# The first two steps of a fused attention and feed-forward kernel, rebuilt

## The chip, the cores and the metric

The program runs on one core of one Trainium2 chip. The metric is the device time of one execution in microseconds (us), the median of several runs. The engines are TensorE (PE; its weight loads are PEld), VectorE (DVE), ScalarE (ACT), GpSimd (POOL) and SyncE (SP). A name with a q behind it (SPq, ACTq) is the engine's queue of instructions that issue transfers or handle semaphores.

## The reference, cut to what matters

```python
# x, ctx: (16, 256, 512); w_gate, w_up: (2048, 512); w_down: (512, 2048), all float32
q = heads(layernorm(x));  k = v = heads(ctx)            # 16 heads of 32
scores = q @ k.T * 32 ** -0.5, causally masked
x = x + softmax(scores) @ v
y = layernorm(x)
x = x + (silu(y @ w_gate.T) * (y @ w_up.T)) @ w_down.T
```

## The kernel before, in words

Every product is computed to float32 accuracy from two or three rounded parts: a value is split into a high part (a rounded copy, on ACT) and a low part (the rest, by a subtraction on VectorE or GpSimd), and three products (high by high, low by high, high by low) are summed in PSUM. A step of the feed-forward part has 16 h tiles (128 of the 2048 hidden values each). Each takes 12 gate and 12 up products, and each pair of h tiles forms a group whose down products (6 for each y tile of 128 tokens) are added to x. With 4 y tiles in hand these are 576 products of 512 columns; with 2 y tiles 384 of 256 columns and 96 of 512, 480 in all.

The 16 batches go through steps. FIRST has one batch (16 heads, ticks 16 to 31) and no feed-forward. SECOND does the attention of a pair of batches (32 heads, ticks 0 to 31) and the feed-forward of FIRST's 2 y tiles. Six MIDDLE steps and LAST_HEADS do attention and 4 y tiles of feed-forward. LAST does the feed-forward of the last 2 y tiles and no attention. A step has 38 ticks of three parts. FIRST's ticks 32 to 35 are run interleaved with SECOND's ticks 0 to 3, so SECOND's own ticks with products are 4 to 37.

Every engine's order is written out by the same function of tick and part, `at(i, t, part, step)`. A tick handles one head: scores (`scores`, L671, or for FIRST four heads at once in `group_scores`, L654), masking on VectorE (L891), exponentials on ACT (L1040). One tick later the probabilities are turned (L691), copied by ACT (L1080) and split by VectorE (L911), three ticks later multiplied with the values (L709) and reduced by VectorE (`collect_head`, L926). After four heads VectorE takes reciprocals (L933), and GpSimd, or for a batch's last group VectorE, scales and adds them to x (`add_heads`, L438 and L444). `part_of` (L147) puts `MM_TICK` products, 15 here, in each tick. So with 480 products ticks 4 to 35 of SECOND hold products and 36 and 37 none.

q and k of four heads come as a fill: TensorE turns them into turn_ps (L650), ACT (L1053) and VectorE (L898) write the high and low parts into the one buffer `split`, and 12 transfers of 64 KB (`fill_from`, L424) put them into `stacks` so that 96 partitions hold one head's parts. Six are issued by SP (j of 0 and 1) and six by ACT (j of 2 and 3); ACT may write `split` again when the previous fill has landed. In FIRST the parts are used where they are (`direct`), without transfers.

The tail of a step normalizes the new x: bn_stats over 512 columns of each y tile (L858), aggregation (L865), y_var (L867), y_rstd by GpSimd (L1183), y_in (L876, one buffer for all tiles), transposes (L723), yt_hi by ACT (L1069), yt_lo by VectorE (L904). The dictionaries TAIL, TAIL_SECOND and TAIL_FIRST say at which tick and part each comes. The next step's products wait for the last yt_lo.

FIRST also brings in the weights. 24 pieces of 512 KB are loaded by ACT (`load_piece`, L1034) into 6 buffers (memory used for other things later) and rounded into `gu_hi` and `dn_hi`, the even ones by ACT (L1120), the odd by GpSimd (L1221), three pieces in two ticks (`pieces_at`). A buffer's next load is issued when its piece is rounded. In SECOND GpSimd computes the low parts of the weights (`gu_lo` L1210, `dn_lo` L1216) one tile ahead of their use from pieces that SP loads again, and SP stores them to HBM (L480, L484), from where later steps read them. After each down group VectorE adds the sum of each y tile to x (`add_down`, L960). `load_batch` (SP, L448) brings the next x and context for q and k when the previous ones have been turned and split; the second one is asked for at tick 24, 8 ticks before its use. During FIRST `keep_busy` (L633) puts extra products on PE at parts 0 and 2.

Of the kernel before, what the change touches and what calls it, by code (L numbers as in the profile page):

```python
# [36 lines left out]
P = 128  # L37
HEADS, HD = 16, 32
EPS = 1e-5
# [11 lines left out]
MM_TICK = {4: 15, 2: 15}  # L51
# [28 lines left out]
Tail = namedtuple("Tail", "stats moments norm turned split")  # L80
# [12 lines left out]
W_BUFFERS = 6  # L93
GU_LO, DN_LO = 3, 2
PIECES_READ = 33
GU_LO_MADE, DN_LO_MADE, LO_KEPT = (32, 1), (35, 2), 34
# [39 lines left out]
def build(nc, x, ctx, gu_w, dn_w, out):  # L136
# [33 lines left out]
    with ExitStack() as stack:  # L170
# [39 lines left out]
        in_stats, y_stats = sb("in_stats", [P, 2, 6]), sb("y_stats", [P, 2, 6])  # L210
# [12 lines left out]
        first_y_ps = (None, None, *down_ps)  # L223
# [10 lines left out]
        w_loaded = [sem(f"w_loaded{n}") for n in range(W_BUFFERS)]  # L234
# [22 lines left out]
        w_hi_done = [sem("w_hi_even_done"), sem("w_hi_odd_done")]  # L257
# [33 lines left out]
        def stack_count(i, g):  # L291

            return STACK_INC * (FILLS // 2 * (i - 1) + g // 2 + 1)

        def direct(i, g):


            return isinstance(i, int) and i == 0 and g < FILLS

        def split_into(i, g):  # L300

            return stacks[:, g % 2, 0:2].rearrange("p h q n -> p (h q) n") if direct(i, g) else split[:]

        def batch(i, b):

            return 2 * i + b - 1

# [8 lines left out]
        def sums(i, k, tile, step):  # L316

            before = 0 if isinstance(i, int) and i == 1 else groups * (T_PAIR * (i - 1) - T_PAIR // 2)
            return before + len(step.fed) * k + tile - step.fed[0]

# [33 lines left out]

        def y_bank(tile, step):

            return (first_y_ps if step is FIRST else y_ps)[tile]
# [18 lines left out]
        assert len(w_buffers) == W_BUFFERS  # L376

        made_early = {18: 0, 19: h_tiles, W_BUFFERS * 4 - 1: 1}
        others = [n for n in range(pieces) if n not in made_early.values()]
        order_read = [made_early[n] if n in made_early else others.pop(0) for n in range(pieces)]  # L380

# [27 lines left out]

        def hi_weights(n):  # L410
# [10 lines left out]
        def fill_from(engine, i, g, j):  # L421

            for r, parts in enumerate((slice(0, 3, 2), slice(0, 4, 3), slice(1, 3, 1))):
                engine.dma_start(stacks[HD * r:HD * r + HD, g % 2, j, :, :].bitcast(F32),  # L424
                                 split[HD * j:HD * j + HD, parts, :].bitcast(F32)).then_inc(stack_loaded[g % 2][j], 16)
# [21 lines left out]
        def _(sp):  # L447
            def load_batch(i, b):  # L448
# [9 lines left out]
                sp.dma_start(ctx_in[:], row(ctx_batch, n)).then_inc(ctx_loaded, 16)  # L458

# [855 lines left out]
```

## Time and profile before

| what | us |
|---|---|
| median of 3 runs (1366.69 to 1371.48) | 1367.64 |
| the profiled execution | 1367.81 |
| its span | 1365.8 |
| PE busy / VectorE / ACT / GpSimd | 1308.3 / 897.5 / 583.6 / 415.2 |
| VectorE's additions of down sums (L960), 249 of 0.684 | 170.1 |
| mean transfer rate, GB/s | 190 |

A busy time counts an engine's own instructions; issuing transfers and waiting on semaphores is not in it. The ends of matmuls are modelled, so that a PE shown busy need not be at its peak. The page cuts the span into 40 slices of 34.1 us. The chain of work that ended last is followed back from the last instruction, at each step to what released it; PE has 86% of it.

### The profile page before, as it was taken

What the parts mean: (1) busy time and instruction counts of PE and PEld (TensorE: products, weight loads), DVE (VectorE), ACT (ScalarE), POOL (GpSimd) and SP (SyncE); (2) the same over time, 40 slices, a digit from 0 to 9 for tenths busy, and PEclk for the clock granted to TensorE, in tenths of its full rate; (3) what the DMA queues carried; (4) which work ended last, traced back from release to release, by engine and by line L of the source; (5) the groups of instructions that cost most, each with busy time, mean ns of one, the idle gap of its engine ahead of it and who ended that gap; (6) DMA issues with size and microseconds to landing.
All of it is one profiled execution on the core that took longest, in us unless ns stands there. A gap on an engine that the chain in (4) does not pass through costs nothing.

```text
span 1365.8 us, 23420 instructions
## 1 busy us (share of the span) xinstructions
PE 1308.3 (96%) x7678; PEld 1064.9 (78%) x7678; DVE 897.5 (66%) x2482; ACT 583.6 (43%) x1229; POOL 415.2 (30%) x397
## 2 busy tenths in 40 slices
PE   6598889999999999999999999999999999999998
PEld 3388777878788877888778877788788877778898
DVE  5666766777676766777667776777667675653433
ACT  6545435443444434554255434454245443431111
POOL 4458642233223322233123322232222331211111
PEclk9789999999999999999999999999999999999999
DMA  8688869787696957978497766879488784842353
GB/s 305 205 265 284 276 210 226 178 188 171 177 210 169 218 136 191 222 165 210 138 237 176 189 159 184 219 159 220 130 217 201 169 221 129 192 131 93 111 201 136
DMA packets 271574, 260.05 MB, mean 190 GB/s; under 512 B 183264, under 2 KB 213984, under 8 KB 271456
## 3 DMA queue, kind: packets, MB, share of 16 engines
q1 hardware_dynamic: 243040, 222.37, 62.2%
q10 hardware_dynamic: 28416, 36.20, 9.7%
q8 instruction: 63, 1.03, 0.3%
q14 instruction: 55, 0.45, 0.1%
HBM read 149.42 MB, written 20.97 MB: 125 GB/s over the span
## 4 chain that ended last, share of the span: by engine, by line
PE 86%; DVE 5%; POOL 2%; issue 2%; DMA 2%; ACTq 2%; ACT 2%; DVEq 0%; POOLq 0%; SPq 0%
PE gate_ps L775 25%; PE up_ps L775 24%; PE down_ps L754 24%; PE pv_ps L709 5%; PE score_ps L680 4%; PE turn_ps L650 2%; ACTq L424 1%; DMA x_in<-x_dram 1%; DVE x_pairs L960 1%; DMA stacks<-split 1%; PE pt_ps L691 1%; DVE y_in L876 1%; ACT probs L1040 1%; POOL gu_lo L1210 1%; PE up_ps L754 0%
## 5 line engine op out<-in xcount | busy, mean ns | idle before, releaser
L1203 POOL TENSOR_TENSOR h_lo<-h_full,h_hi 128x512 fp32r<-128x512 f32 (+1 forms) x144 | 170.4, 1183 | 518.8 <-ACT h_hi L1116 518.8
L1040 ACT ACTIVATE probs<-probs,neg_max 128x128 f32<-128x128 f32 (+1 forms) x512 | 208.7, 449 | 189.4 <-DVE neg_max L891 183.6
L1116 ACT ACTIVATE h_hi<-h_full 128x512 fp32r<-128x512 f32 (+1 forms) x144 | 84.2, 585 | 342.3 <-DVE h_full L950 338.2
L960 DVE TENSOR_TENSOR x_pairs<-x_pairs,down_ps 128x512 f32<-128x512 f32 x249 | 170.1, 684 | 83.2 <-PE down_ps L754 82.6
L775 PE MATMUL gate_ps<-yt_hi,gu_hi 128*128 128x512 f32 (+1 forms) x576 | 215.9, 375 | 8.3 <-DVE h_full L942 6.0
L775 PE MATMUL gate_ps<-yt_hi,gu_lo 128*128 128x512 f32 (+1 forms) x576 | 219.0, 380 | 0.0
L775 PE MATMUL up_ps<-yt_hi,gu_lo 128*128 128x512 f32 (+1 forms) x576 | 218.9, 380 | 0.0
L775 PE MATMUL gate_ps<-yt_lo,gu_hi 128*128 128x512 f32 (+1 forms) x576 | 213.1, 370 | 0.0
L775 PE MATMUL up_ps<-yt_hi,gu_hi 128*128 128x512 f32 (+1 forms) x576 | 212.9, 370 | 0.0
L775 PE MATMUL up_ps<-yt_lo,gu_hi 128*128 128x512 f32 (+1 forms) x576 | 212.3, 368 | 0.0
L891 DVE CUSTOM_DVE_ANT_0 probs<-score_ps,mask 128x128 f32<-128x128 f32 x480 | 152.1, 354 | 80.3 <-PE score_ps L680 78.7
L754 PE MATMUL down_ps<-dn_hi,h_hi 128*128 128x512 f32 x498 | 199.1, 400 | 4.4 <-ACT h_hi L1116 3.7
L754 PE MATMUL down_ps<-dn_hi,h_lo 128*128 128x512 f32 x498 | 201.4, 405 | 0.0
L754 PE MATMUL down_ps<-dn_lo,h_hi 128*128 128x512 f32 x498 | 196.2, 394 | 0.0
L915 DVE SCALAR_TENSOR_TENSOR p_parts<-probs,p_parts 128x384 f16<-128x384 f32 x208 | 126.8, 610 | 51.0 <-ACT p_parts L1087 48.6
L942 DVE SCALAR_TENSOR_TENSOR h_full<-h_full,gate_ps 128x512 f32<-128x512 f32 (+1 forms) x144 | 90.2, 626 | 81.6 <-ACT h_full L1112 81.6
L926 DVE TENSOR_REDUCE heads_out<-pv_ps 128x66 f32<-128x198 f32 x256 | 92.5, 361 | 61.9 <-PE pv_ps L709 59.9
L775 PEld LDWEIGHTS gate_ps<-yt_hi,gu_hi 128*128 128x128 f32 x576 | 109.6, 190 | 25.8 <-DVE h_full L942 10.9
L709 PEld LDWEIGHTS pv_ps<-v_parts,pt 128*128 128x128 f16 x1536 | 80.3, 99 | 57.9 <-issue 56.3
L775 PEld LDWEIGHTS up_ps<-yt_lo,gu_hi 128*128 128x128 f32 x576 | 109.0, 189 | 16.9
L775 PEld LDWEIGHTS gate_ps<-yt_lo,gu_hi 128*128 128x128 f32 x576 | 109.4, 190 | 15.4
L775 PEld LDWEIGHTS gate_ps<-yt_hi,gu_lo 128*128 128x128 f32 x576 | 109.3, 190 | 15.5
(105 smaller groups left out, 1977.1 us busy)
## 6 DMA issues: line engine op xcount, KB each, us to landing
gu_lo<-gu_lo_dram SPq DMA_DIRECT2D x128, 512.0 KB, 4.6
dn_lo<-dn_lo_dram SPq DMA_DIRECT2D x64, 512.0 KB, 4.0
stacks<-split SPq DMA_DIRECT2D x360, 64.0 KB, 2.5
stacks<-split ACTq DMA_DIRECT2D x360, 64.0 KB, 3.1
x_in<-x_dram SPq DMA_DIRECT2D x16, 512.0 KB, 4.7
ctx_in<-ctx_dram SPq DMA_DIRECT2D x16, 512.0 KB, 5.8
gu_lo_dram<-gu_lo SPq DMA_DIRECT2D x16, 512.0 KB, 5.2
out_dram<-x_pairs SPq DMA_DIRECT2D x32, 256.0 KB, 4.4
```

Source lines behind the costliest of these rows:

```text
L680: mm = pe.matmul(score_ps[:, tile * 2 * P:(tile + 1) * 2 * P], s[:, 0, tile * P:(tile + 1) * P], s[:, 1, :], start=True, stop=True)
L709: mm = pe.matmul(pv_ps[:, tile * 3 * VP:(tile + 1) * 3 * VP], pt[:, heads(i, t) % PT, 3 * part + b], v_parts[:, keys, t % HEADS].rearrange ...
L754: mm = pe.matmul(down_bank(a, b, step)[:], (h_lo if term == 1 else h_hi)[:, hh, b * P:(b + 1) * P], dn_lo[:, dn_lo_buffer(i, a), hh] if te ...
L775: mm = pe.matmul((gate_ps, up_ps)[u][:, columns(step)], gu_lo[:, gu_lo_buffer(i, a), u, k] if term == 2 else gu_hi[:, a, u, k], (yt_lo if ...
L891: dve.tensor_tensor_reduce(probs[:, t % 2, lo:hi], scored[:, tile * 2 * P:tile * 2 * P + hi - lo], mask[:, m:], -SCALE, -NEG, ALU.add, ALU ...
L915: dve.scalar_tensor_tensor(out=p_parts[:, heads(i, t) % PT, 1, :], in0=probs[:, t % 2], scalar=P_SCALE, in1=p_parts[:, heads(i, t) % PT, 0 ...
L926: dve.tensor_reduce(heads_out[:, n % 2, :, t % 4, :], pv_ps[:, 0:6 * VP].rearrange("p (q a v) -> p q v a", q=2, a=3), AX.X, ALU.add).then_ ...
L942: dve.scalar_tensor_tensor(out=hf, in0=hf, scalar=1.0, in1=gate_ps[:, columns(step)], op0=ALU.add, op1=ALU.mult).then_inc(gate_free, 1)
L960: dve.tensor_tensor(x, x, down_bank(k, tile, step)[:], ALU.add).then_inc(down_free, 1)
L1040: act.activation(p, p, ACT.Exp, bias=neg_max[:, t % 2, tile:tile + 1], scale=-1.0).then_inc(exp_done, 1)
L1116: act.activation(h_hi[:, j % per, columns(step)], h_full[:, j % 2, columns(step)], ACT.Copy).then_inc(h_hi_done, 1)
L1203: pool.tensor_tensor(h_lo[:, j % per, columns(step)], h_full[:, j % 2, columns(step)], h_hi[:, j % per, columns(step)].bitcast(F32), ALU.s ...
```

## The change

- Weight pieces are loaded by SP instead of ACT, the first five at the very start, into 5 buffers; the last piece has a sixth one, in `attended(0)`. ACT rounds every fourth piece (6), GpSimd the others (18).
- The batch that SECOND's heads 0 to 15 need is loaded at tick 21 of FIRST: x into that sixth buffer, context into the room of `p_parts` (unused so early). `x_in` is written from it when the last group of the batch before has been turned.
- SECOND's first group of four heads is used directly, as in FIRST, with scores in gate_ps, up_ps and the two down_ps; FIRST's y tiles are turned in score_ps and turn_ps instead of the two down_ps.
- In SECOND odd groups are split into `gu_lo[:, 2]` and even ones into `split`, and ACT waits for the fill before the last. The copies of j = 2 are issued by SP there, two ticks after the fill.
- The statistics of y are taken by groups of four heads, two bn_stats of 128 columns each after a group is added, and aggregated over four; y_var is computed by scalar_tensor_tensor. y_in has a second buffer for odd tiles. The ticks and parts of the tails move.
- With 2 y tiles (SECOND, LAST) the down sums of all 8 groups stay in PSUM, and VectorE adds once for each tile; before, 16 times.
- 14 products a tick instead of 15 with 2 y tiles; ticks 4 to 37 of SECOND then hold products, the last one 18.
- Two `keep_busy` more in each part of ticks 32 to 34 of FIRST.

```diff
-MM_TICK = {4: 15, 2: 15}
+MM_TICK = {4: 15, 2: 14}
...
-TAIL = Tail({(21, 0): (0,), (21, 1): (1,), (34, 1): (2,), (34, 2): (3,)}, {(22, 0): 0, (34, 2): 1},
-            {(30, 1): 0, (32, 1): 1, (35, 0): 2, (35, 2): 3}, {(31, 0): 0, (33, 0): 1, (35, 2): 2, (36, 1): 3},
+TAIL = Tail({(22, 0): 0, (34, 1): 1},
+            {(30, 1): 0, (32, 1): 1, (35, 0): 2, (35, 1): 3}, {(31, 0): 0, (33, 0): 1, (36, 0): 2, (36, 1): 3},
             {(36, 2): 0, (37, 0): 1, (37, 1): 2, (37, 2): 3})
...
-TAIL_FIRST = Tail({(34, 1): (2, 3)}, {(34, 1): 1}, {(34, 2): 2, (35, 0): 3}, {(35, 0): 2, (35, 1): 3},
-                  {(35, 0): 2, (35, 2): 3})
+TAIL_FIRST = Tail({(34, 1): 1}, {(34, 2): 2, (35, 0): 3}, {(35, 0): 2, (35, 1): 3}, {(35, 0): 2, (35, 1): 3})
...
-W_BUFFERS = 6
+W_BUFFERS = 5
+BATCH_1_READ = 21
...
-        first_y_ps = (None, None, *down_ps)
+        first_y_ps = (None, None, score_ps, turn_ps)
...
-            return isinstance(i, int) and i == 0 and g < FILLS
+            return i == 0 or (i, g) == (1, 0)
+        def split_buffer(i, g):
+            if i == 1 and g % 2 == 1:
+                return gu_lo[:, 2].rearrange("p u k n -> p (u k n)").rearrange("p (a n) -> p a n", a=4)
+            return split[:]
...
+        def owner_of(n):
+            return 0 if n % 4 == 0 else 1
...
                 if filled_at(i, t - 2, step) is not None:
                     fill_from(sp, i, filled_at(i, t - 2, step), 1)
+                    if step is SECOND:
+                        fill_from(sp, i, filled_at(i, t - 2, step), 2)
...
             load_batch(0, 1)
-            load_x(0, FIRST)
+            for n in range(W_BUFFERS):
+                load_piece(n)
+                if n == 1:
+                    load_x(0, FIRST)
             for t in ticks_of(FIRST):
                 attention(0, t, FIRST)
+                for n in pieces_at(t - 1):
+                    if n + W_BUFFERS < pieces:
+                        load_piece(n + W_BUFFERS)
+                if t == BATCH_1_READ:
+                    load_batch_1()
...
-                                   start=(c == 0), stop=(c == 3 * per - 1))
+                                   start=(c == 0 and (a == 0 or len(step.fed) == T_PAIR)),
+                                   stop=(c == 3 * per - 1 and (a == groups - 1 or len(step.fed) == T_PAIR)))
...
+                if step is FIRST and H_PAIR <= t < H_PAIR + OVERLAP - 1:
+                    keep_busy()
+                    keep_busy()
...
-            def y_stats_of(i, tile):
-                if tile % 2 == 0:
-                    dve.wait_ge(x_att_added, fills(i, 2 * tile + 4))
-                dve.bn_stats(y_stats[:, tile % 2, :], attended(i)[:, tile, :]).then_inc(y_stats_done, 1)
+            def y_stats_of(i, g):
+                dve.wait_ge(x_att_added, fills(i, g) + 1)
+                for n in range(2):
+                    dve.bn_stats(y_stats[:, n, g % 4, :], attended(i)[:, 2 * (g // 4) + n, (g % 4) * P:(g % 4 + 1) * P]
+                                 ).then_inc(y_stats_done, 1)
...
             def add_down(i, k, tile, step):
-                n = sums(i, k, tile, step)
-                dve.wait_ge(down_done, n + 1)
-                if k:
-                    dve.wait_ge(down_free, 2 + n - len(step.fed) + 1)
+                if k < groups - 1 and len(step.fed) == 2:
+                    return
+                dve.wait_ge(down_done, sums(i, k, tile, step) + 1)
...
-                elif not direct(i, g - 1):
-                    for j in range(4):
-                        act.wait_ge(stack_loaded[(g - 1) % 2][j], stack_count(i, g - 1))
+                else:
+                    before = g - 2 if i == 1 else g - 1
+                    if (i, before) != (1, -1) and not direct(i, before):
+                        for j in range(4):
+                            act.wait_ge(stack_loaded[before % 2][j], stack_count(i, before))
...
-                if part == 2 and filled_at(i, t - 1, step) is not None:
+                if part == 2 and filled_at(i, t - 1, step) is not None and step is not SECOND:
                     fill_stack(i, filled_at(i, t - 1, step))
```

## Rows read from the trace of the kernel before

**Rows 1.** The page's 40 slices: PE busy, in tenths.
```profile
PE   6598889999999999999999999999999999999998
```
**Rows 2.** Stretches: start:end, length, busy us by engine, PEclk, DMA share, GB/s.
```profile
11.10:28.60 17.50, 12.49 (x123) 8.18 (x123) 10.57 (x45) 15.07 (x30) 8.15 (x9) 0.90 0.87 311
11.10:75.57 64.47, 39.25 (x329) 27.66 (x330) 40.24 (x143) 41.13 (x85) 30.88 (x30) 0.78 0.77 261
75.57:80.70 5.13, 5.13 (x27) 5.07 (x28) 2.39 (x8) 1.79 (x5) 0.98 (x1) 0.50 0.73 269
80.70:186.00 105.30, 93.69 (x782) 86.47 (x782) 76.05 (x243) 48.26 (x124) 77.24 (x58) 1.00 0.82 261
186.00:198.98 12.98, 8.46 (x49) 6.92 (x48) 8.62 (x20) 3.52 (x7) 2.59 (x4) 0.87 0.54 189
198.98:357.73 158.75, 157.71 (x881) 126.37 (x882) 111.19 (x307) 70.99 (x147) 43.34 (x42) 1.00 0.78 184
1293.90:1361.90 68.00, 68.00 (x481) 63.85 (x479) 23.79 (x47) 12.82 (x32) 11.74 (x16) 1.00 0.50 171
```
**Rows 3.** Waits, whole run: total us, times, longest us.
```profile
PE pt_ps L691 <- DVE pt L911: 13.2, 10, 6.4
PE down_ps L723 <- DVE y_in L876: 6.4, 2, 5.5
PE pt_ps L723 <- DVE y_in L876: 5.6, 6, 0.9
PE down_ps L754 <- ACT h_hi L1116: 3.7, 1, 3.7
```
**Rows 4.** Chain of waits in the second step: start us, us, what.
```profile
87.73 0.33 PE pt_ps L691 x3
88.06 0.27 PE pv_ps L709 x6
...
89.58 0.24 PE score_ps L680 x2
89.82 0.44 PE turn_ps L650 x4
```
**Rows 5.** The same view up to the first product.
```profile
30.56 8.88 DMA x_in<-x_dram
...
57.32 4.67 POOL gu_lo L1210 x2
...
70.00 1.29 DVE y_in L876
...
71.34 1.12 PE down_ps L723 x4
...
73.52 0.79 ACT probs L1040 x2
```
**Rows 6.** First step: a GpSimd cast (busy us, mean ns), ACT's issues (min/median/max ns).
```profile
L1221 POOL CAST gu_hi<-x_pairs 128x1024 fp32r<-128x1024 f32 x5 | 5.1, 1037 | 0.0
...
L1034 ACTq DMA_DIRECT2D x_pairs<-gu_dram x7: 334/453/1302, 6.4 to 48.5; - x7
```
**Rows 7.** Timeline of VectorE, tail of the first step: start us, us.
```profile
64.75 1.29 DVE L858 BATCH_NORM_STATS2 y_stats<-x_pairs 128x6 f32<-128x512 f32 x2
```
**Rows 8.** Second step, 75.57 to 186: groups (busy us, mean ns | idle before), ACT's issues.
```profile
L960 DVE TENSOR_TENSOR x_pairs<-x_pairs,down_ps 128x512 f32<-128x512 f32 x14 | 9.5, 681 | 1.0 <-PE down_ps L754 1.0
...
L1053 ACT ACTIVATE split<-turn_ps 128x512 fp32r<-128x512 f32 x7 | 4.2, 596 | 12.6 <-DMA stacks<-split 12.6
...
L424 ACTq DMA_DIRECT2D stacks<-split x42: 607/626/1752, 83.3 to 175.5; - x42
```
**Rows 9.** Timeline at y_var (start us, us); SP's waits from 75.57 to 186.
```profile
142.60 2.42 DVE L867 TENSOR_SCALAR y_var<-y_moments 128x2 f32<-128x2 f32 x1
142.61 2.38 POOL L1210 TENSOR_TENSOR gu_lo<-gu_raw,gu_hi 128x1024 fp32r<-128x1024 f32 x1
...
SPq L480 <- POOL gu_lo L1210: 43.2, 14, 6.7
```

More of the change, by code:

```diff
@@ L319, in sums, with adds @@
             return before + len(step.fed) * k + tile - step.fed[0]
+        def adds(i, k, tile, step):
+            if len(step.fed) == 2:
+                before = 0 if i == 1 else 2 + groups * T_PAIR * (pairs - 1)
+                return before + tile - step.fed[0]
+            return 2 + groups * T_PAIR * (i - 2) + T_PAIR * k + tile
         def row(array, i):
@@ L353, in gates_ended, with y_buffer @@
             return [a for kind, a, _ in ends[step.fed].get(before, []) if kind == "gate"]
+        def y_buffer(step, tile):
+            if tile % 2 == 0:
+                return y_in[:]
+            return h_full[:, 1] if step is FIRST else v_rest[:].rearrange("p t h d -> p (t h d)")
         def y_bank(tile, step):
@@ L548, in attention @@
                     load_batch(i, 1)
-                if t == 24 and step.batches == 2:
+                if t == 24 and step.batches == 2 and step is not FIRST:
                     load_batch(i, 2)
@@ L589, in store @@
                 for tile in step.fed:
-                    sp.wait_ge(down_free, 2 + sums(i, groups - 1, tile, step) + 1)
+                    sp.wait_ge(down_free, 2 + adds(i, groups - 1, tile, step) + 1)
                     sp.sem_inc(sp_passed, 1)
@@ L718, in turn_y @@
                 pe.wait_ge(y_normed, tokens(i, tile) + 1)
+                if step is FIRST and tile == 3:
+                    pe.wait_ge(turn_lo_done, fills(1, 1) + 1)
                 if tile == 0:
@@ L723, in turn_y @@
                     mm = pe.transpose(y_bank(tile, step)[:, k * P:(k + 1) * P],
[L724 removed]
+                                      y_buffer(step, tile)[:, k * P:(k + 1) * P], ident[:])
                 mm.then_inc(y_turned, 1)
@@ L782, in at @@
                 if part == 0 and t in step.heads:
-                    if step is not FIRST:
+                    if not direct(i, t // 4):
                         scores(i, t)
@@ L872, in y_norm @@
                     dve.wait_ge(y_rstd_done, batch(i, tile // 2) + 1)
-                if tile != step.y_tiles[0]:
-                    dve.wait_ge(y_turned, tokens(i, tile))
-                dve.tensor_scalar(y_in[:], attended(i)[:, tile, :], y_moments[:, tile, 0:1],
+                elif step is FIRST:
+                    for owner in range(2):
+                        dve.wait_ge(w_hi_done[owner], rounded_by(owner))
+                if tile >= 2 and tile - 2 in step.y_tiles:
+                    dve.wait_ge(y_turned, tokens(i, tile - 1))
+                if tile == 1:
+                    dve.wait_ge(v_ready, 2 * batch(i, 2) + 1 if step.batches == 2 else 2 * batch(i, 0) + 2)
+                dve.tensor_scalar(y_buffer(step, tile), attended(i)[:, tile, :], y_moments[:, tile, 0:1],
                                   y_rstd[:, tile:tile + 1], ALU.subtract, ALU.mult).then_inc(y_normed, 1)
@@ L887, in mask_scores @@
                 dve.sem_inc(dve_passed, 1)
-                scored = first_score_ps[t % 4] if step is FIRST else score_ps
+                scored = first_score_ps[t % 4] if direct(i, t // 4) else score_ps
                 for tile, (lo, hi, m) in enumerate(((0, P, P), (P, 3 * P, 0))):
@@ L979, in at @@
                     input_norm(i, INPUT_NORM[t, part])
-                for tile in tail(step).stats.get((t, part), ()):
-                    if tile in step.y_tiles:
-                        y_stats_of(i, tile)
+                if part == 2 and t % 4 == 0 and t - 8 in step.heads and not ends_batch_last(step, t // 4 - 2):
+                    y_stats_of(i, t // 4 - 2)
                 if 2 * tail(step).moments.get((t, part), T_PAIR) in step.y_tiles:
```

134 lines of the change are left out of this document (86 added, 48 removed).

## The prediction

> **What bounds the kernel now.** I read the page's 40 slices first. TensorE (PE) is busy 9 tenths from slice 7 to the end; only the first six, some 200 us, show 5 to 8 [rows 1]. The stages give the sizes [rows 2]. A middle step takes 158.75 us with PE busy for 157.71. The last step does 480 products and nothing else, in 68.0 us. But 11.1 to 75.57 (first step and start of the second, before any product) holds 39.25 us of PE work in 64.47, and the second step from its first product (75.57 to 198.98, 123.4 us) does the same 480 products plus 28 heads. PE starved: at 75.57 it is granted 0.50, the lower of its two levels (1.2 against 2.4 GHz), after waits of up to 6.4 and 5.5 us [rows 3].
>
> What the second step must cost on PE comes from the pieces of the chain in a stretch where PE leads [rows 4]: scores 0.24 us, turning probabilities 0.33, values 0.27, turning q, k or y 0.44. So 28 × 0.24 + 29 × 0.33 + 31 × 0.27 + 11 × 0.44 = 29.5 us, with the 68.0 a floor of 97.5 (estimate). The second step is 26 us above it. The change aims at these 26 and at the 64 ahead of them.
>
> **The first step.** Ticks are read from the starts of the score groups: tick 16 at 11.1, 24 at 28.6, 32 at 56.6.
> Up to tick 32. SP could ask for the next input batch only at 30.56, and it came 8.88 us later [rows 5]; VectorE stands for it, and PE behind VectorE up to 6.4 us [rows 3]. The change loads it at tick 21 into memory that is free: gone. ACT was busy 15.07 of 17.5 us in ticks 16 to 23 [rows 2] without its queue's time, 24 weight issues of some 0.33 to 0.45 [rows 6]: there ACT was the bound, at 2.19 us a tick. It now casts 6 pieces instead of 12 and issues none; GpSimd casts 18 at 1.04 [rows 6], 1.2 us a tick for 0.8, with 8.15 of 17.5 busy before. SP takes the issues. So the transfers come next: by tick 31 they must bring 24 × 0.524 MB of weights, 2.1 of two batches and 0.5 of x, 15.2 MB. At the 311 GB/s of the first eight ticks that is 49 us, at full share (311 / 0.87) 43, from a start near 2; at 2.19 a tick alone tick 32 would stand at 46. I take 50, in the transfers' favour, as one buffer fewer is in flight: 6.6 saved, bounds 2 and 10.
> From tick 32 to the first product, 18.97 us now. (a) The second step's first stack goes direct, so 12 of 24 copies fall away, six of them issues of 0.62 us on ACT; the two ticks and the collecting, 6.5 us, go at 2.19 a tick: 1.3 saved. (b) Two statistics of 128 columns for two of 512 (1.29 us [rows 7]): 0.8, bounds 0.7 and 1.0. (c) The second y_in, 1.29 [rows 5], has its own buffer and runs beside the first transposes: 1.2. (d) Transposes twice 1.12 at the lower level [rows 5]; at the upper about half: 1.0, bounds 0 and 1.1. (e) Between them and the first copy of y PE and ACT first do a head's probabilities (0.79 of it in [rows 5]), 1.9 us in all, because those were late too: 1.9, bounds 0 and 1.9. Sum 6.2, bounds 2.5 and 6.7. What covers GpSimd: two gu_lo, 4.67 us from the last cast [rows 5], end near tick 32 + 5.5, and y_rstd is wanted at + 7. Under 2 us to spare; if casts end later this delays y. The 18 extra warming products stand in PE's idle time.
> First product: 75.6 − 6.6 − 6.2 = 62.8.
>
> **The second step.**
> Clock: 5.13 us from 75.57 at the lower level [rows 2] become half: 2.5, bounds 0 and 2.5.
> End: the last two ticks hold no products now; of 12.98 us PE is busy 8.46 [rows 2], its wait of 3.7 for ACT's h_hi included [rows 3], which stood behind VectorE's statistics. At 14 a tick 480 products fill all 34 ticks (the last has 18), so each y tile has some 2 us of cover a tick: 4.5, bounds 1 and 4.5.
> Middle: 26 − 2.5 − 4.5 leaves 19 us over some 30 ticks. What stands ahead of it [rows 8]: ACT issues 42 copies at 0.626 (26 us), of which half go to SP; ACT waits 12.6 us until the stack copies have left the one split buffer, which a second buffer removes; 14 additions of 0.68 (9.5 us) leave VectorE, since sums stay in PSUM. They overlap one another. Behind them stand GpSimd (busy 77.24 of 105.3 us) and the transfers (share 0.82 [rows 2]); a pace a tenth faster takes both to 0.8 and 0.9. I take half, 9.4, bounds 0 and 17.
> Sum: 123.4 − 16.4 = 107.0 us.
> The price on SP: 21 more issues of 0.6 us, behind waits for gu_lo of 43.2 us in all, the longest 6.7 [rows 9]. A copy for head 4g+2 is issued at tick 4g−2: four ticks, 12 us of cover. Gone, it would cost the lateness once a group.
>
> **The middle steps.** Each loses 0.9 us where PE reaches the y transposes before y_in is written, 5.6 in six steps [rows 3]. The statistics now end one short instruction after the last heads, the norm comes a part of a tick earlier and the transposes five products later: 5.0 saved, bounds 5.6 and 3 lost. VectorE pays 16 short statistics (estimate 4.0 us, at 0.25) for four of 0.65 (2.6), beside 111 busy of 159. The last step keeps its time: the additions it loses lay beside products.
>
> **Sum.** 12.8 + 16.4 + 5.0 = 34.2 us. The profiled execution took 1367.8 us, 0.2 above the median, with a span of 1365.8. Forecast: 1334 us (1333.6).
>
> Of the moved issues the Trainium skill says (DMA: Bandwidth & Descriptors, section Issuing engines are not separate DMA queues) that starting transfers from several engines saves only the sequencer's issue time, usually small beside the transfer. By that rule the middle term would be near its bound of 0 and the sum 1343; the issue time in the rows, 26 us of ACT, is not small here.
>
> **Rivals.**
> A. The middle of the second step does not shrink: GpSimd's chain (gu_lo, h_lo, dn_lo, each behind a product or a store) or the transfers take over. For: GpSimd works 73% there. Against: none of PE's longest waits names it [rows 3]. 9.4 is lost: 1343.
> B. The first step stays with the transfers, five buffers in flight at some 300 GB/s, and gu_lo ends late: first product near 71 with half the lower level kept. 1333.6 + 8.2 + 1.3 = 1343. Against: weights start to come 4 us earlier.
> C. GpSimd and VectorE hold each other. y_var, an operation on two columns, took 2.42 us once, as long as the gu_lo of 2.38 that started with it [rows 9]. If each of six more casts holds one VectorE instruction for its 1.04 us, 6 us: 1340. The Trainium skill has this contention for the SBUF interfaces that the two share (GPSIMD Engine Reference, Key points).
> D. Slower: SP's queue becomes the bound of the second step. It carries nine stack issues a group (5.5 us of 12), any of which may stand behind a gu_lo wait; PE then waits once for each of seven groups. It decides from 34 / 7 = 5 us a group on. At the longest wait, 6.7, and one issue, 7.3 us, it is 51 − 34 = 17 slower: 1385. Against: the 12 us of cover.
> E. New waits eat the gain: two y tiles now sit in turn_ps and score_ps and hold back the second step's third group until y_lo is written, and the casts run late. Within 0.5%: 1365.
>
> **Numbers.** Forecast 0.60, A 0.15, B 0.11, C 0.07, D 0.03, E 0.04. What can be told from no change is 0.5%, 6.8 us. Low end: the best bounds together, 3.4 + 0.5 + 7.6 + 0.6 = 12 below, 1321; I give 1320. High end: A and B together, 1352. Outside is what is left of D, E and mixtures. Faster 0.93, same 0.04, slower 0.03.
>
> **What would show it.** In the changed profile: tick 32 near 50; first gate product near 63 with the clock at the upper level; second step 107 us to the next; no wait of ACT for stacks; no y_in wait in middle steps, 158.75 down to 157.9. A first product after 68, a second step over 115 us or a middle step over 159 makes its part wrong; the same total from other parts would be luck.

## The result and the profile after

The changed kernel takes 1356.26 us (median of 7 runs, 1352.88 to 1360.6), the kernel before beside it 1366.69 (7 runs): ratio 0.9915, 95% interval 0.9888 to 0.9942. In a second series, label e0_changed below, it was 1356.37 against 1368.43, ratio 0.9916 (0.9903 to 0.9929). The medians differ by 10.4 and 12.1 us, and both ratios say 11.5 us. So the gain is some 11.5 us, not 34, and the time lies above the range of 1320 to 1352.

One thing has to be known to read single profiles: the changed kernel's runs differ, and the longer ones have the lower mean granted clock. The seven of the first series go from 1352.9 us at 0.993 to 1360.6 at 0.985, about 1 us for each 0.001. The profiled run shown here, 1352.9, is one of the two shortest; the profiled run of e0_changed took 1356.7 (span 1354.7) and stands beside it in the table.

The stretches of the changed kernel (start:end, length, busy us of each engine, PEclk, DMA share, GB/s), to be read against [rows 2]:

```profile
11.20:52.17 40.97, 26.85 (x265) 17.50 (x269) 27.85 (x110) 27.50 (x61) 24.50 (x27) 0.92 0.78 290
52.17:70.23 18.06, 11.22 (x94) 8.51 (x95) 14.69 (x43) 7.67 (x18) 12.08 (x9) 0.81 0.59 187
70.23:178.00 107.77, 96.43 (x809) 90.07 (x807) 75.28 (x258) 51.41 (x130) 77.12 (x60) 0.98 0.85 272
178.00:189.83 11.83, 7.10 (x46) 6.11 (x47) 6.44 (x10) 2.19 (x5) 3.58 (x3) 1.00 0.52 178
70.23:189.83 119.60, 103.53 (x855) 96.18 (x854) 81.72 (x267) 53.61 (x135) 80.70 (x62) 0.99 0.82 263
189.83:347.60 157.77, 157.37 (x883) 126.21 (x882) 112.26 (x320) 71.75 (x148) 43.44 (x42) 1.00 0.77 187
1278.90:1346.90 68.00, 68.00 (x482) 63.91 (x480) 14.17 (x33) 12.81 (x32) 11.74 (x16) 1.00 0.50 171
```

The first score group of the second step starts tick 32, at 52.17. The first product stands at 70.23; the next step's first, which bounds the second step as in the prediction, at 189.83. What lies behind it is the middle steps and the end.

| us | before | forecast | changed, shown | e0_changed |
|---|---|---|---|---|
| tick 32 | 56.6 | 50.0 | 52.2 | 53.4 |
| tick 32 to first product | 19.0 | 12.8 | 18.1 | 17.7 |
| second step | 123.4 | 107.0 | 119.6 | 123.7 |
| from there to the end of the span | 1166.8 | 1161.8 | 1161.1 | 1159.8 |
| span | 1365.8 | 1331.6 | 1350.9 | 1354.7 |

The last term came as forecast. The other two hold the miss. PE's waits, whole run (total us, times, longest), beside [rows 3]:

```profile
PE turn_ps L746 <- DVE x_in L959: 7.9, 3, 4.3
PE score_ps L824 <- DVE y_in L994: 5.4, 1, 5.4
PE pt_ps L789 <- ACT probs L1149: 5.2, 7, 1.3
PE pt_ps L789 <- DVE pt L1029: 4.5, 5, 1.4
PE gate_ps L878 <- POOL gu_lo L1318: 3.7, 3, 1.7
PE pt_ps L824 <- DVE y_in L994: 2.7, 1, 2.7
```

The six waits of middle steps for y_in (5.6 us) are gone, and so is the 6.4 us wait for the second batch. The tail's wait for y_in stays, 5.4 us instead of 5.5. New are single waits for x_in and for a y_in near the end of the second step (2.7), and GpSimd's gu_lo is named. Why VectorE is late with x_in is seen one engine further, on GpSimd's timeline (start us, us, the idle time before in brackets):

```profile
35.74 1.04 POOL L1329 CAST gu_hi<-x_pairs 128x1024 fp32r<-128x1024 f32 x1 [4.51 <-DMA x_pairs<-gu_dram]
...
39.40 1.04 POOL L1329 CAST dn_hi<-gu_raw 128x1024 fp32r<-128x1024 f32 x1
40.40 0.71 POOL L1283 TENSOR_TENSOR in_rstd<-in_var,minus_half 128x2 f32<-128x2 f32 x1
```

GpSimd stood 4.51 us for a weight piece, and the small in_rstd of batch 1, which every later head needs, stands behind three casts, this one the first of them.

The second step's chain of waits (start us, us, what) is the largest change against [rows 4]:

```profile
102.20 2.12 POOL dn_lo L1324
...
104.53 1.16 POOL v_parts L1306
105.69 0.69 POOL h_lo L1311
106.38 2.34 POOL gu_lo L1318
108.72 0.59 POOL heads_out L496
...
109.50 0.57 issue
110.07 0.74 POOL h_lo L1311
110.81 1.92 POOL gu_lo L1318
112.72 3.17 issue
...
115.93 2.40 POOL dn_lo L1324
```

For 16 us the chain names no engine but GpSimd. In 3.17 us of it ("issue") GpSimd was idle: its own timeline has a wait of 2.77 us for a down product there, ahead of the dn_lo at 115.93. So it is a chain of dependent operations, with an idle stretch in it. The waits of ACT for stacks, 12.6 us in [rows 8], are gone.

The third thing is how VectorE and GpSimd stand beside each other in the tail, ahead of the first product:

```profile
57.77 2.35 POOL L1318 TENSOR_TENSOR gu_lo<-x_pairs,gu_hi 128x1024 fp32r<-128x1024 f32 x1
...
62.93 1.12 POOL L1300 TENSOR_TENSOR v_rest<-p_parts,v_parts 128x512 f32<-128x512 f32 x1
64.01 2.53 POOL L1324 TENSOR_TENSOR dn_lo<-dn_raw,dn_hi 128x1024 fp32r<-128x1024 f32 x1
```
```profile
58.88 1.52 DVE L496 TENSOR_TENSOR heads_out<-heads_out,quotient 128x256 f32<-128x256 f32 x1
...
63.00 1.34 DVE L994 TENSOR_SCALAR y_in<-x_pairs,y_moments,y_rstd 128x512 f32<-128x512 f32 x1 [0.81 <-POOL y_rstd L1288]
64.26 0.55 DVE L1029 SCALAR_TENSOR_TENSOR pt<-pt_ps,pt 128x384 f16<-128x384 f32 x1
64.72 2.10 DVE L994 TENSOR_SCALAR h_full<-x_pairs,y_moments,y_rstd 128x512 f32<-128x512 f32 x1
```

Each long VectorE operation ends about when the GpSimd operation beside it ends: 58.88 + 1.52 = 60.40 against 57.77 + 2.35 = 60.12; 64.34 against 64.05; 66.82 against 66.54. Whether they are held there, an experiment has to say.

The kernel before has the same neighbours in its tail, GpSimd first:

```profile
68.47 2.53 POOL L1216 TENSOR_TENSOR dn_lo<-dn_raw,dn_hi 128x1024 fp32r<-128x1024 f32 x1
```
```profile
70.00 1.28 DVE L876 TENSOR_SCALAR y_in<-x_pairs,y_moments,y_rstd 128x512 f32<-128x512 f32 x1 [0.74 <-PE down_ps L723]
```

There too the second y_in ends 0.28 us after dn_lo, at 71.28, which is 3.87 us after y_rstd's end (67.41). In the changed kernel it starts earlier, beside the first transposes as planned, and ends 3.86 us after y_rstd's end (66.82 against 62.96).

### The profile page after: what moved, and what is told of

Same layout as the page of the kernel before. It is cut to its first block, busy times and chain, and to the rows that moved or that the text cites. A ratio compares the mean times of both kernels' runs of the same rounds, so it can differ in the third digit from the quotient of the medians.

```text
span 1350.9 us, 23501 instructions
## 1 busy us (share of the span) xinstructions
PE 1302.6 (96%) x7707; PEld 1061.4 (79%) x7712; DVE 889.9 (66%) x2550; ACT 578.1 (43%) x1223; POOL 421.4 (31%) x403
## 4 chain that ended last, share of the span: by engine, by line
PE 86%; POOL 5%; DMA 3%; issue 2%; DVE 2%; ACT 1%; SPq 0%; ACTq 0%; DVEq 0%; POOLq 0%
PE up_ps L878 25%; PE gate_ps L878 25%; PE down_ps L856 24%; PE pv_ps L807 5%; PE score_ps L778 4%; PE turn_ps L746 2%; POOL gu_lo L1318 2%; DMA pt<-p_parts 1%; DMA x_in<-x_dram 1%; DMA x_pairs<-gu_dram 1%; POOL dn_lo L1324 1%; DMA stacks<-split 1%; PE pt_ps L789 1%; PE up_ps L856 0%; DVE x_pairs L1080 0%
## 5 line engine op out<-in xcount | busy, mean ns | idle before, releaser
L1080 DVE TENSOR_TENSOR x_pairs<-x_pairs,down_ps 128x512 f32<-128x512 f32 x221 | 150.4, 684 | 63.5 <-PE down_ps L856 62.9
L1069 DVE SCALAR_TENSOR_TENSOR h_full<-h_full,up_ps 128x512 f32<-128x512 f32 (+1 forms) x144 | 89.6, 622 | 64.4 <-PE up_ps L878 64.0
```

The lines of the kernel that those rows point to most:

```text
L1069: dve.scalar_tensor_tensor(out=hf, in0=hf, scalar=0.5, in1=up_ps[:, columns(step)], op0=ALU.mult, op1=ALU.mult).then_inc(up_free, 1)
L1080: dve.tensor_tensor(x, x, down_bank(k, tile, step)[:], ALU.add).then_inc(down_free, 1)
```

## The experiments

Theories. **G**: GpSimd's chain of low parts bounds the second step (rival A's mechanism). **T**: the transfers do. **C**: GpSimd's operations hold VectorE's, that is, a VectorE operation does not end before the GpSimd operation beside it does. **P**: the prediction, that ACT's issues and waits, the group sums and 15 products a tick stood ahead.

All seventeen runs, with the marks of each profiled run and the median and ratio to the kernel before (95% interval). "Second" is first product to next step's first product.

| run | tick 32 | to first product | second | median | ratio |
|---|---|---|---|---|---|
| changed, first series | 52.2 | 18.1 | 119.6 | 1356.3 | 0.9915 (0.9888 to 0.9942) |
| e0_changed | 53.4 | 17.7 | 123.7 | 1356.4 | 0.9916 (0.9903 to 0.9929) |
| a1_small_lo | 51.5 | 17.6 | 111.2 | 1342.0 | 0.9806 (0.9785 to 0.9827) |
| a2_small_moves | 50.2 | 17.7 | 116.0 | 1349.3 | 0.9858 (0.9835 to 0.9881) |
| a3_fifteen | 50.7 | 17.9 | 117.5 | 1353.5 | 0.9882 (0.9860 to 0.9904) |
| a4_half_casts | 53.0 | 17.2 | 122.1 | 1355.0 | 0.9894 (0.9876 to 0.9912) |
| b1_hold | 50.7 | 15.8 | 122.4 | 1352.4 | 0.9887 (0.9871 to 0.9903) |
| b2_dn_by_dve | 53.8 | 17.7 | 120.2 | 1353.3 | 0.9886 (0.9871 to 0.9902) |
| b3_all | 54.3 | 14.7 | 116.9 | 1349.0 | 0.9855 (0.9839 to 0.9870) |
| c1_group_sums | 53.1 | 17.7 | 123.6 | 1358.5 | 0.9928 (0.9908 to 0.9947) |
| c4_old_stacks | 53.1 | 17.9 | 123.7 | 1358.5 | 0.9935 (0.9918 to 0.9951) |
| d1_warm | 52.7 | 14.6 | 123.8 | 1354.5 | 0.9907 (0.9888 to 0.9926) |
| d3_best | 53.0 | 14.6 | 118.6 | 1352.8 | 0.9889 (0.9871 to 0.9907) |
| f1_rstd_first | 51.8 | 18.0 | 119.7 | 1354.9 | 0.9910 (0.9888 to 0.9931) |
| f2_all_late | 52.7 | 14.9 | 117.3 | 1350.5 | 0.9871 (0.9850 to 0.9892) |
| f3_all | 51.5 | 15.0 | 120.0 | 1350.5 | 0.9880 (0.9859 to 0.9902) |
| g1_early_read | 49.7 | 14.5 | 117.1 | 1350.2 | 0.9866 (0.9833 to 0.9899) |
| g2_neither | 49.2 | 18.1 | 105.9 | 1336.8 | 0.9771 (0.9742 to 0.9800) |

The table also gives the scatter of single profiles. The second step, untouched, took 119.6, 123.7, 122.4, 123.8, 122.1 and 119.7 (mean 121.9) in six kernels that differ only elsewhere; tick 32 came from 50.7 to 53.8 in the ten runs whose first step up to there is the changed one (mean 52.4). The stretch from tick 32 to the first product lies between 17.6 and 18.1 in the seven where it is untouched. So a difference of tick 32 or of the second step below 2 us is not read; and as the series differ a little, kernels are compared by their ratios (0.001 is 1.4 us).

Much of the scatter of the second step is TensorE's clock. These are the kernel before and e0_changed, to be read beside 70.23:189.83 above (columns as there):

```profile
75.57:198.98 123.41, 107.28 (x854) 98.46 (x854) 87.06 (x271) 53.56 (x135) 80.81 (x62) 0.96 0.78 254
```
```profile
71.16:194.88 123.72, 107.05 (x856) 99.66 (x854) 81.75 (x267) 53.91 (x135) 80.67 (x62) 0.95 0.80 255
```

The two profiles of the changed kernel differ by 4.1 us, and 3.5 of them are PE's busy time, 107.05 at a clock of 0.95 against 103.53 at 0.99. What is left when the busy time is taken off, PE's idle time, hangs less on the clock. In the second step it is 16.1 us before and 14.6 to 18.5, mean 16.1, in the six kernels named: the change took nothing from it.

**The second step: GpSimd or the transfers?**

a1_small_lo works out only a part of the low parts:
```diff
+                w = slice(0, 8 * P if j < 2 else P)
-                pool.tensor_tensor(flat(gu_lo[:, j % 2]), raw, flat(gu_hi[:, j].bitcast(F32)), ALU.subtract
+                pool.tensor_tensor(flat(gu_lo[:, j % 2])[:, w], raw[:, w], flat(gu_hi[:, j].bitcast(F32))[:, w], ALU.subtract
```


> Leaves out seven eighths of the low parts of gu_lo 2 to 15 and of dn_lo 1 to 7, which GpSimd works out in the second step (the first two and the first are whole, and all transfers stay). Theory G (GpSimd's chain h_lo, gu_lo, dn_lo bounds the second step): 14 x 2.1 + 7 x 2.1 = 44 us leave GpSimd, and the second step (first product to the first product of the next) falls from 119.6 to some 107, the whole by 12. Theory T (the transfers bound it): it stays at 117 to 120, and SP's waits for gu_lo turn into waits for transfers. Theory V (VectorE's and ACT's chain of a head bounds it, score to mask to exponential to probabilities): within 3 of 119.6 as well, but then with TensorE waiting for probabilities. The first product stays at 70 in all three.

a2_small_moves moves only a part of the weights, in load_piece, load_gu, load_dn, keep_gu_lo and keep_dn_lo:
```diff
-                sp.dma_start(w_buffers[w_buffer_of(n)], source).then_inc(w_loaded[w_buffer_of(n)], 16)
+                w = slice(0, P if W_BUFFERS <= n < pieces - 1 else 8 * P)
+                sp.dma_start(w_buffers[w_buffer_of(n)][:, w], source[:, w]).then_inc(w_loaded[w_buffer_of(n)], 16)
```


> Moves only 128 of 1024 columns of weight pieces 5 to 22, of the reloads of the raw weights and of the stores of low parts in the second step (so most of the weights keep values that are not theirs; every instruction of the engines stays). Theory T: tick 32 falls from 53.0 to 49 to 50, GpSimd's 4.5 us wait for a piece is gone, the second step falls from 119.6 to 110 or less. Theory G: tick 32 within 1 of 53 or down by what the waits in GpSimd's order held back (up to 3), the second step 116 to 120, since GpSimd's 76 us of work and its order stay.

g2_neither makes both edits.

> Both leave-outs at once: seven eighths of GpSimd's low parts in the second step (a1) and seven eighths of most weight transfers of the first and the second step (a2). a1 left the second step at 110.8 us with the transfers' share at 0.9 to 1.0. If the transfers are the next in row: another 3 to 5 us, second step (with the next 268.6 in a1) 263.5 to 266, total 1332 to 1336. If not (TensorE itself, which a1 shows busy for 19.8 of 20 us in its middle): only the first step gains its 2 us, second step with the next 267 to 269, total 1338 to 1341.

The second step of a1, a2 and g2 (columns as above; the first and the last row end 0.3 and 0.5 us ahead of the next step's first product, which the table goes by):

```profile
69.16:180.10 110.94, 104.69 (x852) 97.89 (x851) 75.64 (x267) 53.82 (x135) 42.79 (x62) 0.96 0.87 285
```
```profile
67.97:183.92 115.95, 101.64 (x856) 94.70 (x855) 82.10 (x268) 53.90 (x135) 80.68 (x62) 1.00 0.40 113
```
```profile
67.26:172.60 105.34, 101.71 (x852) 95.33 (x851) 75.30 (x267) 53.45 (x135) 42.73 (x62) 0.99 0.44 122
```

GpSimd's load taken away, 38 us of its 80.7, brings 111.2 instead of 121.9: 10.7 us, and the run 1342.0 instead of 1356.3. The transfers' load taken away, share 0.82 down to 0.40, brings 116.0: 5.9 us at the mean, 3.6 against the shortest, 119.6. 3.5 of it did not last: a2's next step took 161.25 us where the others take 157.3 to 158.7, 2.0 of it a single wait of PE for an addition on VectorE, the rest unexplained. Both away: 105.9, and PE is busy for 101.7 of 105.3. PE's idle time says the same without most of the clock: 16.1 us at the mean, 6.3 in a1, 14.3 in a2, 3.6 in g2. So G holds and leads, and behind it stands PE. T alone takes away 1.8 of idle time, which is within the scatter of the six; behind G it is worth 2.6, and the rest of the 5.3 us between a1 and g2 is PE's busy time, at a clock of 0.96 and 0.98. Only with both loads away does the second step take what was forecast, 107.

**14 products a tick.**
```diff
-MM_TICK = {4: 15, 2: 14}
+MM_TICK = {4: 15, 2: 15}
```


> 15 products a tick in the second step again, all else as changed. As predicted (14 a tick is worth the most of the 4.5 us at the end of the step): slower by 2 to 4.5 us, the two last ticks hold no products and TensorE is busy under 9 of 13 us there. Theory G: the pace is set by GpSimd for each weight column, so 15 a tick only makes it run ahead into its waits and fall back at the end: within 2 us.

It is not slower, as the prediction would have it. The ratio is 0.0034 lower than that of e0_changed, 4.6 us, but the two intervals touch, and that of the first series overlaps. The profiled second step is 4.4 shorter (117.5 against 121.9) and PE's idle time in it 10.9 us; this profile is also the shortest of the kernel's five runs, 1348.5 against a median of 1353.5. The five other kernels at 15 a tick have 116.9 to 120.0, but VectorE makes their dn_lo, and their idle time, 13.3 to 14.7, is like the 13.5 of b2_dn_by_dve, which has that and 14 a tick. So a gain from 15 is likely and not shown. What differs near the end of the step is seen on the two timelines. At 14 a tick (the changed kernel; GpSimd, then VectorE):

```profile
177.10 0.70 POOL L1288 TENSOR_TENSOR y_rstd<-y_var,minus_half 128x2 f32<-128x2 f32 x1 [2.13 <-DVE y_var L978]
177.77 2.34 POOL L1324 TENSOR_TENSOR dn_lo<-dn_raw,dn_hi 128x1024 fp32r<-128x1024 f32 x1
...
177.84 2.55 DVE L994 TENSOR_SCALAR y_in<-x_pairs,y_moments,y_rstd 128x512 f32<-128x512 f32 x1 [0.21 <-POOL y_rstd L1288]
```
At 15 a tick (a3_fifteen):
```profile
172.80 2.39 POOL L1324 TENSOR_TENSOR dn_lo<-dn_raw,dn_hi 128x1024 fp32r<-128x1024 f32 x1 [2.46 <-PE down_ps L856]
...
178.33 0.70 POOL L1288 TENSOR_TENSOR y_rstd<-y_var,minus_half 128x2 f32<-128x2 f32 x1 [2.45 <-DVE y_var L978]
...
179.09 0.54 DVE L994 TENSOR_SCALAR y_in<-x_pairs,y_moments,y_rstd 128x512 f32<-128x512 f32 x1
```

14 a tick moves the last group of down products, and with it dn_lo 7, to right behind y_rstd, so that it lies beside the y_in of the third tile: 2.55 us instead of 0.54. PE waits 2.7 for it with some 30 products of the second step still behind it in its queue, and 2.3 for h_hi a little later. In e0_changed the clock then went to the lower level for the products behind the wait:

```profile
185.40:188.60 3.20, 3.20 (x17) 3.20 (x16) 0.00 (x0) 0.36 (x1) 0.73 (x1) 0.50 0.63 210
```

17 pieces of PE's work in 3.2 us of which half would do, 1.6 us lost. In the profile shown first it did not fall there (1.00 from 178.0 to 189.83). The hold is not the whole of it: at 14 a tick PE also waits 3.7 us in three waits for gu_lo in the second step, at 15 a tick 0.8. No run took either away alone.

**The hold (C).**
```diff
             def weights_dn_lo(k):
-                if k:
+                if k == 0:
+                    pool.wait_ge(y_normed, 2)
+                else:
```
and the same wait ahead of the first v_rest of the second step.

> As changed, but GpSimd starts the first v_rest of the second step and dn_lo 0 only once VectorE has written the two normed y tiles. Theory C (GpSimd's operations with two inputs hold VectorE's for their length): the two y_in, 1.34 and 2.10 us now, take 0.55 each, and the first product comes 2 to 2.5 us earlier against tick 32 (17 us after it now, 14.7 then). Theory W (they are long for their own reasons, or the heads' chain through ACT sets the time): the first product stays 16 to 17.5 us behind tick 32, or comes later by the 1.1 to 3 us for which v_rest and dn_lo start later. Total: 2 less, or the same.

VectorE in the tail of b1_hold:

```profile
61.36 0.55 DVE L994 TENSOR_SCALAR y_in<-x_pairs,y_moments,y_rstd 128x512 f32<-128x512 f32 x1 [0.81 <-POOL y_rstd L1288]
61.83 0.55 DVE L1029 SCALAR_TENSOR_TENSOR pt<-pt_ps,pt 128x384 f16<-128x384 f32 x1
62.29 0.54 DVE L994 TENSOR_SCALAR h_full<-x_pairs,y_moments,y_rstd 128x512 f32<-128x512 f32 x1
```

0.55 and 0.54 instead of 1.34 and 2.10, and the tail (tick 32 to the first product) is 15.8 instead of 17.8, the mean of the seven: C holds, with 2.0 us here.

**Warming in the idle stretch**, on top of the hold:
```diff
+                if step is FIRST and (t, part) == (H_PAIR + OVERLAP - 1, 0):
+                    for n in range(20):
+                        keep_busy()
```


> The hold of b1_hold, and 20 more warming products (0.21 us each, 4.3 us) on TensorE just ahead of the first y transposes, in its idle stretch of 4.5 to 5.4 us. If that idle stretch is what took the clock to the lower level (term d of the prediction's tail): the two groups of four transposes take 0.6 to 0.7 us instead of 1.12, and the first product comes 1.5 to 2.5 us earlier against b1_hold, 13.5 to 14.3 us after tick 32. If not: 15.8 as there, or later by what the extra products overrun.

PE's timeline, d1_warm:

```profile
58.89 4.91 PE L726 MATMUL score_ps<-mask,ident 128*128 128x512 bf16 x22
63.63 0.60 PE L824 MATMUL score_ps<-ident,y_in 128*128 128x128 f32 x4
64.46 0.66 PE L824 MATMUL turn_ps<-ident,h_full 128*128 128x128 f32 x4 [0.23 <-DVE h_full L997]
```

The transposes run at the upper level (1.11 and 1.12 at the lower), and the tail is 14.6: another 1.2, where 1.5 to 2.5 were expected. The 18 warming products of the change itself lie ahead of the idle stretch, not in it. The run as a whole is not faster than b1_hold, 0.9907 against 0.9887 with overlapping intervals; its profiled second step was one of the long ones, 123.8.

**Old parts alone.** a4_half_casts gives half of the casts back to ACT (`owner_of` returns `n % 2`); c1_group_sums takes the sums out of PSUM again (`start=(c == 0)`, `stop=(c == 3 * per - 1)`, one addition each); c4_old_stacks returns to ACT the copies that had moved, half of its old ones and a quarter of all, and has one split buffer (`before = g - 1`).

> ACT rounds 12 of the 24 weight pieces again and GpSimd 12 (6 and 18 as changed). If ACT's 2.19 us a tick was the pace and GpSimd now takes the load well (prediction): tick 32 later by 3 to 6 us, total slower by 3 to 6. If GpSimd's casts hold back in_rstd and the first gu_lo, and hold VectorE's operations (rivals B and C): tick 32 no later than 53, the first gu_lo ends earlier by up to 3 us, total within 2 us or faster.

> As changed, but the sums of the down products of the second and the last step leave PSUM for each group again: 28 more additions of 0.68 us on VectorE (14 in each of the two steps). Prediction (they were part of what stood ahead of the second step's middle): second step slower by 2 to 5 us. Theory G (VectorE has slack beside GpSimd): within 1.5 us, total within 2. The last step stays at 68.

> As changed, but in the second step ACT issues the copies of the third head of each group again (SP has no part of them), and there is one split buffer, so ACT waits for the copies before it splits the next q and k. Prediction (ACT's 26 us of issues and its 12.6 us of waits stood ahead of the second step): second step slower by 3 to 8 us, with waits of ACT for stacks of 8 us and more. Theory G (GpSimd leads, ACT has slack): within 2 us; ACT's waits come back without TensorE waiting longer.

a4: tick 32 at 53.0, ratio 0.9894 against 0.9916, no slower. The casts' move to GpSimd bought nothing that shows; with 12 casts on ACT PE waited 11.2 us in all for probabilities, against 5.2 with 6, and still tick 32 came no later. The weight issues stayed on SP in a4, so it says nothing of them. c1 is 0.0012 above e0_changed, 1.6 us, c4 0.0019, 2.6 us; both intervals overlap with that of e0_changed, so neither gain is shown. c4's ACT waits for stacks came back with 6.9 us, and PE's longest wait for a stack was 1.1 us. That is G's side, as far as it goes: the two were put back one at a time, and at 14 a tick, with GpSimd in the lead.

**Relieving GpSimd for good.** b2_dn_by_dve takes the subtraction for dn_lo 1 to 7 from GpSimd's queue and puts it behind the same waits on VectorE's:
```diff
+                dve.tensor_tensor(dn_lo[:, 0], dn_raw[:], dn_hi[:, per * (a + 1):per * (a + 2)].bitcast(F32),
+                                  ALU.subtract).then_inc(dn_lo_done, 1)
```


> As changed, but VectorE makes dn_lo 1 to 7 (of 1024 columns) in the second step. Theory G (GpSimd bounds it, 44 us off it were worth 8.8): 7 x 2.39 = 16.7 us off GpSimd are worth 3.3, less what VectorE's 7 x 1.2 add where its heads lead: second step with the next 277.4 down to 274 to 276, GpSimd busy from 81 to 64. Rival (VectorE, busy 71 of 102, is as near to bounding): 277 to 281.

> The hold of b1_hold, dn_lo by VectorE, 15 products a tick in the second step, and ACT rounding weight pieces 14, 18, 21 and 23 too (10 of 24 in all). Theory G with C: tick 32 at 50 to 51.5 (GpSimd has four casts of 1.04 us less behind in_rstd), first product at 65 to 67 instead of 70.2, second step with the next at 272 to 274 instead of 277.4: total 1344 to 1348. If GpSimd's order is not what leads: within 4 us of 1356.

> The hold, the 20 warming products, gu_lo 1 made behind the two normed y tiles too (so that no operation of GpSimd holds VectorE's last scaling of 1.34 us, 0.42 alone), dn_lo 1 to 7 by VectorE, 15 products a tick in the second step. Theories G and C: first product 1 us earlier than in d1_warm against tick 32 (12.5 to 13.5 us), second step with the next 271 to 275 us, total 1342 to 1347. Rival (gu_lo 1, now 5 us later, holds back the second gate, or the second step is set by a clock that falls after each wait): first product as said, but total 1349 to 1353.

b2: 0.0030 below e0_changed, 4.1 us, more than G gave it. But its second step, 120.2, is within the scatter, and with the next step it took 277.6 us, which is in the rival's range, so where the 4.1 us come from is not shown. b3_all, with everything, has the lowest median of the kernels that still do all the work: 1349.0, where 1344 to 1348 were expected, ratio 0.9855, whose interval lies wholly below that of e0_changed. Its tick 32 missed (54.3; ACT's four more casts made PE wait up to 4.0 us for probabilities). d3_best took no gain from moving gu_lo 1: the scaling did fall to 0.42 us, the tail stayed at 14.6, and the total, 1352.8, is where its rival had it.

**The first step up to tick 32.** f1 moves GpSimd's casts behind its other work of a tick; f2 and f3 add it to b3; g1 issues the loads of batch 1 at tick 18 (`BATCH_1_READ = 18`) in b3.

> As changed, but in each tick of the first step GpSimd does what the heads and the norms need (in_rstd, scaled heads, v_rest) ahead of its casts of that tick. Theory G1 (the order on GpSimd's queue sets the first step): in_rstd of batch 1 ends one cast, 1.0 us, sooner, the last group's ticks are shorter by 1 to 2 us: tick 32 at 50.5 to 52 (52.2 to 53.4 now), first product 1 to 2 us earlier. Rival (the transfers set it): the casts that wait 3.5 to 4.5 us for a piece still stand ahead, tick 32 within 0.5 of 52.8.

> b3_all (the hold, dn_lo 1 to 7 by VectorE, 15 products a tick, four more casts on ACT) with the 20 warming products and with the order of f1_rstd_first. G, C and G1: first product at 65 to 67, second step with the next 271 to 275, total 1345 to 1348, 1 to 3 below b3_all's 1349.0. If the gains of the first step are given back by clock dips in the second: within 1.5 of b3_all.

> f2_all_late with the casts as changed (6 by ACT, 18 by GpSimd). If ACT's four more casts hold back probabilities (tick 32 was 54.3 in b3_all against 50.7 to 53.8 in the nine others): 1 to 2 us faster than f2_all_late. If they take load off the engine that leads: 1 to 2 slower.

> b3_all (the hold, dn_lo by VectorE, 15 a tick, four more casts on ACT), with the loads of batch 1 issued at tick 18 instead of 21. If the piece that GpSimd waits for (3.3 to 4.6 us, in ten runs) is late because these loads stand ahead of it, the wait moves to ticks 20 to 23 and no longer stands ahead of in_rstd: tick 32 at 51 to 52.5 (54.3 and 52.7 with these casts), total 1346 to 1348. If the volume is what counts, the wait returns elsewhere: within 1.5 of b3_all's 1349.0.

f1: 51.8 against a mean of 52.4, inconclusive; GpSimd still stood 3.6 us for the piece. f2 and f3 do not add to b3. g1's profiled run is the best of all marks (tick 32 at 49.7, first product 64.15, 1343.6 us), GpSimd's wait for the piece 1.6 instead of 4.5; but its four other runs took 1348.9 to 1351.4, so nothing is claimed. a2 and g2, with small pieces, have 50.2 and 49.2, and GpSimd's wait for the piece is gone in a2: the transfers hold 2 to 3 us of this stretch, which is little more than the scatter of tick 32.

## Why the prediction was wrong

It forecast 34.2 us and got some 11.5, in the right direction. Each mark of the kernel before is that of one profile and scatters like the others. By its own steps (in [rows 1] the third of the first six slices shows 9, not 5 to 8; nothing hangs on it):

**Tick 32 at 50.** It came at 52.4 (mean of ten): 4.2 of 6.6 gained. The rest is most likely the transfers, with 50.2 and 49.2 in a2 and g2, by rival B's mechanism. That the casts had to leave ACT was not borne out: with its 12 of 24 back, tick 32 did not move (a4). What the weight issues were worth was not tried.

**The tail, 12.8.** It took 17.8 (mean of seven), 1.2 gained of 6.2. Term c, the second y_in in a buffer of its own, gained nothing. It was priced at 1.29 us, the length in the trace, and that was already a held length: alone it is 0.54. v_rest and dn_lo stood beside the y_in of the kernel before as well. With its buffer the operation started earlier and took 2.10, as its end is set by dn_lo's: 3.87 and 3.86 us after y_rstd. b1 moves the two GpSimd operations and gives 2.0 us back. Term b came out at its 0.8: the two statistics take 0.49 us instead of 1.29. Term d, the upper clock level, was not reached, because the idle stretch of 5 us ahead of the transposes stayed; d1 gives 1.2 back. With both the tail is 14.6; the 1.8 left are of terms a and e, which were not measured. The prediction had asked only whether GpSimd would be done in time, not what it would hold meanwhile. The contention stood there as rival C with 7 in 100, priced at the casts and in general at 6 us; its costliest places in these profiles, the y_in of the tail and of the end, were not looked for.

**The second step, 107.** It took 121.9 (mean of six), 1.5 gained of 16.4, which is within the scatter, and PE's idle time in it stayed at 16.1 us. This is the step that failed. The middle term (9.4) rested on ACT's queue and VectorE's additions standing ahead of GpSimd's 77 us and a DMA share of 0.82. Put back one at a time, the additions and the stack copies cost 1.6 and 2.6 us (c1, c4), no more than the scatter. Most of GpSimd's low parts left out gave 10.7, and the transfers with them 5.3 more, half of that less busy time of PE at a higher clock. GpSimd's chain, rival A's, is what bounds the step. The rule that was weighed against the moved issues, the Trainium skill's (DMA: Bandwidth & Descriptors, section Issuing engines are not separate DMA queues), that they save only the issuing engine's time, was the better guide: c4, which moves a quarter of the copies back and takes the second buffer away, costs 2.6 us. Rival A had this and was given 0.15, on the ground that no long wait of PE named GpSimd. That was the error of reading: GpSimd stood behind ACT and VectorE in the chain, and busy for three quarters of the stretch, in operations that hang on one another, it had no tenth to give. The end term, 4.5 gained from 14 a tick, was not there: back at 15 the kernel is not slower, and its profiled step is 4.4 shorter, with the hold above and the waits for gu_lo gone. The clock term, 2.5, did not come on the whole either: 0.96 before, 0.95 to 0.97 in five of the six kernels and 0.99 in the sixth, as the clock fell in other places.

**The floor**, 97.5: PE is busy for 101.6 us in the second step of a2, at a clock of 1.00, so it was 4 short.

**Middle steps, 5.0.** 5.7 in the profile shown, 7.0 in e0_changed; the waits for y_in are gone as written, a step takes 157.8 against 157.9 forecast. The last step kept its 68.0.

**Rival D** did not happen: SP's longest wait for gu_lo fell from 6.7 to 5.9, and PE's longest wait for a stack copy in any of the profiles was 2.2 us, once, in d1_warm. The cases A and B together, 1352, were nearest; the 4 us above them may be the end term and the hold, which no single run shows.

Not settled: why a2's next step was 3.5 us longer, what 14 a tick costs and by which wait, and what decides in which of the idle stretches the clock falls.

## What to carry to other kernels

An engine busy for some 70% of a stretch, as GpSimd was here, is a candidate for its bound even where no wait names it; take its work away in an experiment before you move other work onto it. When you reorder, list for each VectorE operation on the path which GpSimd operation will now lie beside it, and let GpSimd's long ones wait until the short ones on the path are done. Before a duration from a trace goes into a sum, compare it with the same operation elsewhere in the trace: 1.29 us was 0.54 and a hold. Spreading products more evenly was no gain by itself here: it also moves what hangs on them.

## What the runs showed of the hardware

**A hold lasts as long as the GpSimd operation, and only some VectorE operations are held.** y_in (128x512, both sides in SBUF) takes 0.54 to 0.55 us alone and 1.34, 2.10 and 2.55 beside GpSimd subtractions; the scaling 0.42 alone, 1.52 beside gu_lo. Each of these four ends 0.28 or 0.29 us after the GpSimd operation. The copy of a head's probabilities from PSUM took 0.55 at 64.26, while dn_lo ran from 64.01 to 66.54. The Trainium skill has this rule (SBUF — State Buffer, section Who interferes with whom): VectorE and GpSimd share one pair of ports, taken for a whole instruction by whoever is first, and VectorE contends for it only with two inputs in SBUF or in a two-port mode. By that rule the scaling is held, y_in is if it runs in such a mode, and the copy from PSUM, with one input in SBUF, is not; the trace agrees, with the figures above.

**The same program differs by 8 us, and its mean granted clock with it**: 0.993 and 1352.9, 0.985 and 1360.6. Behind the same wait of PE of 2.7 us, near the end of the second step, it stayed at the upper level in one profiled run and was at 0.50 for 3.2 us in the other.

**A GpSimd cast of 1024 columns takes 1.04 us, as long as ACT's, a GpSimd subtraction of as many 2.35.** So moving a cast to GpSimd costs no more time than it frees; it also has a place in the order: in_rstd, 0.71 us, came behind the casts and the 4.51 us wait of one of them.
